# Adding the even and odd spectral products on GpSimd ahead of the inverse transform

### What does this kernel compute?

```python
def _L0_attn_ref(u, log_dt, A_real, A_imag, C_real, C_imag, D):
    K = _s4d_kernel(log_dt, A_real, A_imag, C_real, C_imag, seq_len)
    n_fft = 2 * seq_len
    u_f = jnp.fft.rfft(u, n=n_fft, axis=1)
    k_f = jnp.fft.rfft(K, n=n_fft, axis=-1).T
    y = jnp.fft.irfft(u_f * k_f[None], n=n_fft, axis=1)[:, :seq_len]
    y = y + D * u
    return jax.nn.gelu(y, approximate=False)
...
x = _layernorm(x + _L0_attn_ref(x, ...), axis=-1)
x = _layernorm(x + _L0_xattn_ref(x, ctx_512, itok_BxS2xS_0_7, ...), axis=-1)
x = _layernorm(x + _L0_ffn_ref(x, ...), axis=-1)
```

### Which lines change?

For groups 1 to 3, GpSimd adds part w = 1 of the spectral products onto part w = 0, for half q = 0 (`sum_e`) and for half q = 1 (`sum_o`), each a 128 x 512 addition in fp32. TensorE then makes one product by `gmat` for each half, two per group instead of four, and each of them waits for its own sum. VectorE's multiplications are the same four per group, in the order ue, ve, uo, vo instead of ue, uo, ve, vo, and stand one or two slots earlier for groups 1 and 2. Group 0 is unchanged.

```diff
-    "mul_ue": -13, "mul_uo": -11, "mul_ve": -9, "mul_vo": -8, "inverse": -7, "gelu": -7,
+    "mul_ue": -14, "mul_ve": -12, "mul_uo": -11, "mul_vo": -10, "sum_e": -10, "sum_o": -8, "inverse": -7, "gelu": -7,
...
-MULS = ("mul_ue", "mul_uo", "mul_ve", "mul_vo")
+MULS = {"mul_ue": 0, "mul_ve": 2, "mul_uo": 1, "mul_vo": 3}
+SUMS = ("sum_e", "sum_o")
...
 LATE = {
...
-    2: {"mul_ue": 17, "mul_uo": 18, "mul_ve": 19, "mul_vo": 20, "inverse": 21, "gelu": 21, "z1": 22,
+    2: {"mul_ue": 16, "mul_ve": 17, "mul_uo": 18, "mul_vo": 19, "sum_e": 18, "sum_o": 20, "inverse": 21, "gelu": 21, "z1": 22,
...
-    3: {"mul_ue": 21, "mul_uo": 22, "mul_ve": 23, "mul_vo": 24, "inverse": 26, "gelu": 25, "z1": 27,
+    3: {"mul_ue": 21, "mul_ve": 22, "mul_uo": 23, "mul_vo": 24, "sum_e": 23, "sum_o": 25, "inverse": 26, "gelu": 25, "z1": 27,
...
+            def spectrum_sum(g, q):
+
+                pool.wait_ge(S["mul"], 4 * (g - 1) + 2 * (q + 1))
+                u, v = uv[g][:, GT * q:GT * (q + 1)], uv[g][:, GT * (2 + q):GT * (3 + q)]
+                tt(u, u, v, ALU.add).then_inc(S["ysum"], 1)
+
...
                 if t < NB * G:
                     low(t)
+                for q, stage in enumerate(SUMS):
+                    if (g := due(stage, t)) is not None:
+                        spectrum_sum(g, q)
...
-                for k, stage in enumerate(MULS):
+                for stage, k in MULS.items():
                     if (g := due(stage, t)) is not None:
                         multiply(g, k)
...
             def inverse_turn(g):
-                pe.wait_ge(S["mul"], 4 * g)
-                inverse(t_ps, uv[g], slice(0, GT)).then_inc(S["inverse"], 1)
+                for q in range(2):
+                    pe.wait_ge(S["ysum"], 2 * (g - 1) + q + 1)
+                    last = mm(t_ps[L * q:L * q + L, :], gmat[:, :], uv[g][:, GT * q:GT * (q + 1)], start=True, stop=True)
+                last.then_inc(S["inverse"], 1)
```

More of the change, by code:

```diff
@@ L190, in s4d_moe_ffn_decoder @@
             "par ffn ids gws x win wout w1 w2 gstore "
-            "nhalf cst iota table turned gturn gmat uv uve kr ki hmul hinv hgelu mul inverse gelu "
+            "nhalf cst iota table turned gturn gmat uv uve kr ki hmul hinv hgelu mul ysum inverse gelu "
             "exp dre mag rest sin zm zhi inv den qpow pp pq red kp kturn kt kf dchain pchain "
```

### What did one profiled run look like?

One profiled execution on the slowest core, in us unless ns is written; L12 is line 12 of the kernel. 1 busy time (PEld: TensorE's weight loads), 2 busy tenths in 40 slices (PEclk: granted clock), 3 DMA queues, 4 the chain that ended last, 5 costly groups with the idle time before them and its releaser, 6 DMA issues.

```text
span 218.3 us, 2420 instructions
## 1 busy us (share of the span) xinstructions
PE 172.0 (79%) x654; PEld 109.6 (50%) x654; DVE 176.6 (81%) x379; ACT 121.5 (56%) x217; POOL 143.5 (66%) x141
## 2 busy tenths in 40 slices
PE   0774885889999899694999997999977899467640
PEld 0331221134446676182688775888855666245420
DVE  7899999777664479689266999998999877988981
ACT  5589120122324834134579777879546878739732
POOL 7799948457554888438487995999774782062422
PEclk9999596589999999699999999999999699958885
DMA  4970003525066699520000000000000010001002
GB/s 170 415 295 0 2 0 96 97 86 114 0 96 134 183 218 243 180 109 0 0 0 3 0 0 0 0 5 2 0 0 0 2 48 3 0 0 48 2 2 96
DMA packets 6190, 14.45 MB, mean 66 GB/s; under 512 B 512, under 2 KB 640, under 8 KB 5792
## 3 DMA queue, kind: packets, MB, share of 16 engines
q1 hardware_dynamic: 6176, 14.30, 22.9%
HBM read 13.18 MB, written 1.11 MB: 65 GB/s over the span
## 4 chain that ended last, share of the span: by engine, by line
PE 23%; DVE 17%; POOL 10%; issue 9%; ACT 3%; POOLq 0%; ACTq 0%; DVEq 0%
PE bank L966 7%; POOL hb_l L431 7%; PE bank L962 7%; PE bank L963 6%; DVE scr L828 3%; POOL rs L421 3%; DVE stat L750 2%; PE bank L945 2%; DVE tbuf L745 2%; PE bank L970 1%; DVE tbuf L845 1%; DVE ppow L769 1%; DVE scr L769 1%; DVE uv L745 1%; DVE tbuf L838 1%
## 5 line engine op out<-in xcount | busy, mean ns | idle before, releaser
L431 POOL TENSOR_TENSOR hb_l<-scr,hb_h 128x512 fp32r<-128x512 f32 x64 | 90.7, 1429 | 34.6 <-ACT hb_h L547 34.4
L828 DVE SCALAR_TENSOR_TENSOR scr<-bank,gbuf 128x512 f32<-128x512 f32 x64 | 43.5, 684 | 27.3 <-PE bank L966 22.0
L547 ACT ACTIVATE hb_h<-scr 128x512 fp32r<-128x512 f32 x64 | 39.9, 629 | 42.8 <-DVE scr L828 42.3
L421 POOL TENSOR_TENSOR rs<-ve,nhalf 128x4 f32<-128x4 f32 x11 | 13.2, 1201 | 24.6 <-DVE ve L764 24.6
L962 PE MATMUL bank<-xt_h,win_h 128*128 128x512 f32 x64 | 27.5, 430 | 0.0
L966 PE MATMUL bank<-xt_l,win_h 128*128 128x512 f32 x64 | 25.6, 401 | 0.2 <-DVE xt_l L781 0.2
L962 PE MATMUL bank<-hb_h,wout_h 128*128 128x512 f32 x64 | 25.7, 401 | 0.1
L963 PE MATMUL bank<-xt_h,win_l 128*128 128x512 f32 x64 | 25.5, 398 | 0.0
L963 PE MATMUL bank<-hb_h,wout_l 128*128 128x512 f32 x64 | 25.4, 397 | 0.0
L966 PE MATMUL bank<-hb_l,wout_h 128*128 128x512 f32 x64 | 25.4, 396 | 0.0
L938 PE MATMUL bank<-gbuf,pairs 128*32 128x512 f32 x32 | 19.7, 747 | 4.2 <-DVE gbuf L723 4.1
(11 more groups left out here) (183 smaller groups left out, 326.6 us busy)
## 6 DMA issues: line engine op xcount, KB each, us to landing
gbuf<-gates SPq DMA_DIRECT2D x7, 1024.0 KB, 11.8
xs<-in_x_dram SPq DMA_DIRECT2D x1, 1024.0 KB, 5.1
gbuf<-in_w_in_dram SPq DMA_DIRECT2D x1, 1024.0 KB, 7.1
gbuf<-in_w_out_dram SPq DMA_DIRECT2D x1, 1024.0 KB, 10.4
gbuf<-gates SPq DMA_DIRECT2D x2, 512.0 KB, 6.7
out_dram<-scr SPq DMA_DIRECT2D x4, 256.0 KB, 2.5
gbuf<-in_gate_id_dram SPq DMA_DIRECT2D x1, 512.0 KB, 7.9
gbuf<-in_gate_w_dram SPq DMA_DIRECT2D x1, 512.0 KB, 8.7
```

The costliest lines, as they stand in the source:

```text
L421: tt(rs[o][:, :], ve[o][:, :], nhalf[:, :], ALU.pow).then_inc(s_power[k], 1)
L431: tt(hb_l[:, n % RING, :], gated[n % RING], hb_h[:, n % RING, :].bitcast(F32), ALU.subtract) \
L547: av(hb_h[:, n % RING, :], gated[n % RING], ACT.Copy).then_inc(S["hi"], 1)
L828: stt(gated[n % RING], h_ps[n % HR], 0.0, gate_g[g % NGB][:, e * GT:(e + 1) * GT], ALU.max, ALU.mult).then_inc(S["gated"], 1)
```

### How long did it take before?

| | us |
|---|---|
| median of 3 runs | 218.35 (218.34 to 220.34) |
| the profiled execution, its own time | 220.04 |
| its span | 218.3 |
| PE busy | 172.0 (79%) |
| DVE busy | 176.6 (81%) |
| ACT busy | 121.5 (56%) |
| POOL busy | 143.5 (66%) |

### Faster or slower?

New time over old: 1.0186, so slower.

| | before | after |
|---|---|---|
| median, runs side by side | 219.06 us (218.34 to 220.34) | 223.36 us (222.79 to 223.59) |
| ratio | | 1.0186, 95% interval 1.0125 to 1.0247 |
| the profiled execution's own time, its span | 220.04, 218.3 us | 223.31, 221.6 us |

What follows compares the result with a forecast made beforehand. TensorE runs its list in order and later work waits for it, so the end of each inverse counts. The terms 0.5 + 1.3 - 1.4 gave a gain of 0.4 us, so 217.9 us, range 216.0 to 219.8.

Steps and rivals of the forecast that it cites:

- half the products is half the time: At the inverses of groups 1 to 3: halved products; one product left behind the sum in group 1 takes about 0.5 us.
- the gain at group 1: Inverse of group 1: second sum ends near 66.3, inverse near 66.8 instead of 67.3, 0.5 us gained.
- the term of group 2: Inverse of group 2: GpSimd done at 90.7, inverse ends near 91.6 instead of 92.9, 1.3 us gained.
- The term of group 3: Inverse of group 3: five GpSimd operations to 106.2, TensorE waits, ends near 106.7 instead of 105.3, 1.4 us lost.
- The way to a slower kernel that the prediction had named: GpSimd's backlog after slot 25 holds low parts, group 3's wait stays, other gains hidden: 219.8 us; over 1% slower, chance 0.14.
- the later stages pass the shift on without growing it: After the inverses: PE, VectorE and GpSimd nearly full, so the shift, a gain of 0.4 us, is passed on without growing.

### Why was the prediction wrong?

The prediction was 217.9 us, a gain of 0.4 from three terms: 0.5 gained at the inverse of group 1, 1.3 gained at that of group 2, 1.4 lost at that of group 3. The kernel took 223.36 us where the kernel before took 219.06 beside it. The range ended at 219.8, below the result. Two steps failed: a product was counted at half of what it costs by itself, and TensorE's lower clock was not counted, neither in the row from which the price of group 2 was taken nor after the new wait of group 3.

**The main cause is the second sum of group 3.** GpSimd comes to it after a low part, the first sum and two low parts in an unbroken row from 100.25 to 106.88 us, while TensorE has been free for the inverse since 103.94. Its inverse, from start to TensorE's next work, takes 4.00 us instead of 1.87, and after that stop TensorE is granted 1.2 GHz for the next slot, which costs 1.4 us more (107.94 to 111.35 is 3.41 us; 105.26 to 107.27 was 2.01). That makes 3.5 us. With only group 3 changed the kernel took 222.57 us beside 218.23, 3.3 us by the ratio; with group 3 put back and the other two changed, 220.12, 1.3 us by the ratio. The two add up to 4.6, close to the 4.1 that the ratio gives for the whole change. By the medians, group 3 alone costs 4.3 us and the other two 1.9, the same order. All six traces of kernels with group 3 changed show TensorE's clock fall to 1.2 GHz at or right after this inverse; the two with group 3 as before show 2.4 GHz throughout it.

**The first step that failed: half the products is half the time.** The prediction took a product behind a sum as 0.5 us, a quarter of the 1.94 us that four had taken. It is 1.0 us. The four products write alternately into partitions 0 to 63 and 64 to 127 of the bank, and two such products run side by side: with a wait for both sums ahead of them, the pair took 1.08 us, as long as one by itself. The Trainium skill, "TensorE: Matmul & The Clock Gate", section "Why this matters for your kernels", says that products of few output columns which land in different column groups run at the same time; the traces agree, with 1.08 us for two and 1.07 for one. By separate waits the change takes the pairs apart, and two products in a row cost 2.0 us, more than the 1.87 of the four. So the change removes nothing from TensorE's time: had the pairs been kept and nothing waited, it could have saved 0.8 us per group (1.87 less 1.08), an estimate. This alone turns the gain at group 1 into a loss: the sum ended at 66.38, as forecast (66.3), yet TensorE went on 2.30 us after the start of the inverse and not 1.4 (66.8 less 65.36).

**The second step that failed: the term of group 2 was taken from a stretch at the lower clock.** The 3.55 us of the old inverse there were read as its price. But in that execution TensorE ran at 1.2 GHz in it:

```profile
90.00:91.00 1.00, 1.00 (x4) 0.24 (x2) 0.72 (x6) 0.00 (x0) 0.14 (x1) 0.50 0.46 186
```

At 2.4 GHz the same eight instructions take 1.87 us, as in groups 1 and 3. In an execution of the kernel with groups 1 and 2 changed that kept 2.4 GHz, the new inverse of group 2 took 2.75 us. At the full clock the gain of 1.3 us is thus a loss of 0.9. In the profiled execution of the changed kernel the clock fell too, about when the wait of 0.68 us for the second sum ended, so its inverse took 3.59 us, no less than the old 3.55, and it stayed low through the next products:

```profile
93.00:94.00 1.00, 1.00 (x3) 0.81 (x3) 0.00 (x0) 0.37 (x1) 0.15 (x1) 0.50 0.79 190
```

The three products behind the inverse took 1.44 us (92.67 to 94.11) where they had taken 0.80 (92.80 to 93.60), 0.6 us more. GpSimd's part of the term was right: its second sum ended at 90.8, forecast 90.7.

**The term of group 3 had the right mechanism and too small a size.** The wait behind five operations of GpSimd was forecast to last to 106.2 and lasted to 106.88, half a microsecond of it the offset that the lower clock of group 2 had left. Missing were the 0.5 us of the product and the clock, which the prediction put at nothing: 1.4 us in one trace of the changed kernel, 1.8 in another. Moving the second sum ahead of one low part let the product begin 1.27 us earlier, and the kernel took 221.1 us in two executions and 223.28 in two others; in the traced one of these the lower clock took 0.9 us back. Filling the wait with nine unread products, with the sum where it was, gave 221.55 beside 223.46: so the empty TensorE costs time beyond the wait itself. No trace of one of the shorter filled executions exists, so that it was the clock which gave this back stays inferred. The way to a slower kernel that the prediction had named was half right: the new wait was not made up, but GpSimd's backlog held no low part afterwards, as GpSimd itself sat idle for 3.13 us until 110.01.

**Right was that the later stages pass the shift on without growing it.** The delay is 4.08 us at slot 27, 4.10 at 126 us, and 3.3 at the end. VectorE's busy time rose by 6.8 us, partly from multiplications that now meet GpSimd's work: three of the four of group 1 took 1.75 to 1.77 us where all four had taken 0.68 to 0.69. But TensorE's waits for VectorE at the inverses did not grow (2.10 us in group 2 where it was 2.51, 1.86 in group 3 in both). Between the two profiled executions the waits for the sums, the pairs taken apart and the clock make up the whole 4.08 us at slot 27: 0.55 us at the start of the inverse of group 3, 2.13 in it, 1.40 after it. The kernel before also ran in about 218 us in some of its executions, and where these saved their 2 us, no trace shows.

### What carries over to other kernels?

Before counting a product as saved, see whether it ran beside another: a group x8 in 1.94 us against one x2 in 1.07 tells it. If an engine that is late in its list produces an operand, one wait for all operands keeps small products in pairs, but what matters more is that the producer's work stands ahead of its backlog, and that TensorE has other work in the meantime. The clock after a new wait has a price of its own and needs a term in the sum. A duration read from a row holds for the clock of that stretch: read the granted clock beside it before it goes into a sum.

### What did the runs show of the hardware?

TensorE's wait was charged twice here. In the changed kernel it stood from 102.1 to 106.9 us with one product in between and then had 1.2 GHz for three microseconds; the kernel before had the gap of 1.9 us ahead of the inverse too, and kept 2.4 GHz. Where the clock falls differs from one execution to the next: in one trace of the changed kernel at 108, in the other already in the product at 104.05 (1.58 us for 1.07), with only group 3 changed ahead of the product at 106.06 (1.97 us). In group 2 of the kernel before, TensorE stood for 2.51 us ahead of the inverse, and the clock was 0.60 of full from 89 to 90 us and 0.50 from 90 to 92.

A two-input operation on VectorE and one on GpSimd slowed each other in these traces. The timelines of DVE and of POOL in the kernel after:

```profile
59.04 1.77 DVE L755 TENSOR_TENSOR tbuf<-tbuf,ki 128x512 f32<-128x512 f32 x1
...
58.78 1.48 POOL L432 TENSOR_TENSOR hb_l<-scr,hb_h 128x512 fp32r<-128x512 f32 x1 [0.21 <-ACT hb_h L557]
60.22 1.74 POOL L440 TENSOR_TENSOR tbuf<-tbuf 128x512 f32<-128x512 f32 x1
```

The multiplication that began in the midst of GpSimd's work took 1.77 us, where the last one of group 1 in the kernel before took 0.68 alone, and the sum took 1.74 where the next one, at 65.11, took 1.27.
